# One head pair's keys and queries in each step, an earlier row maximum in odd steps, and the second norm's two rows in two steps

## What was changed

A piece q now makes, for one head pair j, the keys (3 matmuls) into the left half of the bank and the queries (12 matmuls) into the right half. Both halves are written out by one copy and one subtraction, through a view of the arena in which the key region and the query region are the two values of one index. The order of the matmuls, not their number, is changed: 15 in each step. On VectorE, in odd steps the row maximum stands right behind the reciprocal, ahead of the residual update of steps 3 and 7. The second norm of a group writes one row in step 2 and one in step 3, ahead of the lowering of the piece, where it wrote both rows at the end of step 2.

```diff
+        kq = halves(arena[:, k_at:2 * q_at - k_at]).rearrange("p (j r) -> p j r", j=2)
+        def kq_part(g, l, m):
+            at = (g % 2) * 4096 + l * 2048 + m * 256
+            return kq[:, :, at:at + 256]
...
                     wait(pe, pr_lo, q if q >= 6 else q - 1, 16, it)
                     if q in (0, 1):
                         pe.wait_ge(b_lo, 4 + 4 * q)
-                    if q == 1:
+                    if q == 0:
                         pe.wait_ge(kr_lo, 1)
                     if j == 0:
                         wait(pe, xT1_in[g % 2], 32 * (g // 2 + 1), 32, it)
-                    if j == 1:
                         wait(pe, ropeT_step, 5 * (g + 1), 10, it)
-                    for half in range(2):
-                        mp = 2 * (j // 2) + half
-                        cols = slice(mp * P, (mp + 1) * P)
-                        o = piece_bank(q)[:, half * 256:(half + 1) * 256]
-                        if j % 2 == 0:
-                            for n in range(3 * KT):
-                                t, (a, w) = n // 3, PASSES[n % 3]
-                                mm = pe.matmul(o, lhsT=B_w[:, a, t, cols], rhs=xT1[g % 2][:, w, t, :],
-                                               start=(n == 0), stop=(n == 3 * KT - 1))
-                        else:
-                            for n, (a, w) in enumerate(PASSES):
-                                mm = pe.matmul(o, lhsT=Kr_w[:, a, cols], rhs=kvT[g % 2][:, w, :],
-                                               start=(n == 0), stop=(n == 2))
+                    cols = slice(j * P, (j + 1) * P)
+                    for n, (a, w) in enumerate(PASSES):
+                        pe.matmul(piece_bank(q)[:, 0:256], lhsT=Kr_w[:, a, cols], rhs=kvT[g % 2][:, w, :],
+                                  start=(n == 0), stop=(n == 2))
+                    for n in range(3 * KT):
+                        t, (a, w) = n // 3, PASSES[n % 3]
+                        mm = pe.matmul(piece_bank(q)[:, 256:512], lhsT=B_w[:, a, t, cols], rhs=xT1[g % 2][:, w, t, :],
+                                       start=(n == 0), stop=(n == 3 * KT - 1))
                     mm.then_inc(pr_mm, 1)
...
-                    if q == 9:
-                        act.wait_ge(b_mm, 4)
-                    act.copy(dst[:, HI, jp, :],
+                    act.copy(kq_part(g, HI, j),
                              piece_bank(q)[:, :].rearrange("p (m n) -> p m n", m=2)).then_inc(pr_hi, 1)
...
                 links(*((1,) if m == 0 else ()))
+                if k % 2 == 1:
+                    row_max(k + 6, it)
                 if k % 4 == 3 and within(k // 4, NB):
...
                     dve.scalar_tensor_tensor(out=x1[b % 4], in0=o_bank[b % 2][:, :], scalar=tanh_sb[:, 0:1],
                                              in1=x1[b % 4], op0=ALU.mult, op1=ALU.add).then_inc(x1_done, 1)
-                if k % 2 == 1:
-                    row_max(k + 6, it)
...
                 if k % 2 == 0:
                     row_max(k + 6, it)
+                if m in (2, 3):
+                    norm_2(m - 2, g2, g1, it)
                 q = k + 12
...
-                    lower(dst[:, LO, jp, :], piece_bank(q)[:, :].rearrange("p (m n) -> p m n", m=2),
-                          dst[:, HI, jp, :]).then_inc(pr_lo, 1)
+                    lower(kq_part(g, LO, j), piece_bank(q)[:, :].rearrange("p (m n) -> p m n", m=2),
+                          kq_part(g, HI, j)).then_inc(pr_lo, 1)
...
                 if m == 1:
                     norm_1(g1, it)
-                if m == 2:
-                    norm_2(g2, g1, it)
...
-            def norm_2(g2, g1, it):
+            def norm_2(s, g2, g1, it):
                 if within(g2, NG):
+                    b = 2 * g2 + s
                     wait(dve, rsqrt_step, RSQRT_OPS * (g1 + 1), 2 * RSQRT_OPS, it)
-                    for s in range(2):
-                        b = 2 * g2 + s
-                        wait(dve, xn2_lo, b - 1, 4, it)
-                        wait(dve, l2_mm, b - 1, 4, it)
-                        dve.tensor_scalar(xn2[:, s, :], x1[b % 4], mean_var[:, s, 0:1], rstd[:, s:s + 1],
-                                          ALU.subtract, ALU.mult).then_inc(xn2_ready, 1)
+                    wait(dve, xn2_lo, b - 1, 4, it)
+                    wait(dve, l2_mm, b - 1, 4, it)
+                    dve.tensor_scalar(xn2[:, s, :], x1[b % 4], mean_var[:, s, 0:1], rstd[:, s:s + 1],
+                                      ALU.subtract, ALU.mult).then_inc(xn2_ready, 1)
```

More of the change, by code:

```diff
@@ L101, in build @@
         BM_region = arena[:, bm_at:taken[0]]
+        k_at = taken[0]
         k_region = words(2 * NPAIR * 512)
@@ L104, in build @@
         Kr_w = halves(words(H * R)).rearrange("p (l n) -> p l n", l=2)
+        q_at = taken[0]
         q_region = words(2 * NPAIR * 256)
@@ L904, in upper_piece @@
                     g, j = q // 8, q % 8
-                    jp = slice(2 * (j // 2), 2 * (j // 2) + 2)
-                    dst = (qT, kT)[j % 2][g % 2]
-                    if q == 9:
-                        act.wait_ge(b_mm, 4)
-                    act.copy(dst[:, HI, jp, :],
+                    act.copy(kq_part(g, HI, j),
                              piece_bank(q)[:, :].rearrange("p (m n) -> p m n", m=2)).then_inc(pr_hi, 1)
```

## The program it belongs to

```python
# attention, 16 heads, rank R = 64
q_hk    = (layernorm(x) @ Wq.T).reshape(b, s, 16, 128)
q_big   = einsum('bshk,hkq->bshq', q_hk, w_kc_q)
kv_rope = kv_c * cos + rotate_half(kv_c) * sin
q_r     = einsum('bshq,hqr->bhsr', q_big, W_qr)      # queries
k_r     = einsum('bld,hdr->bhlr', kv_rope, W_kr)     # keys
attn    = softmax(einsum('bhsr,bhlr->bhsl', q_r, k_r))
ctx_c   = einsum('bhsl,bld->bhsd', attn, kv_rope)
out     = einsum('bhsd,hkd->bshk', ctx_c, w_kc_kv).reshape(b, s, 2048) @ Wo.T
x       = x + tanh(g_xattn) * out
# feed-forward on layernorm(x): 8 experts, top 2, each token at most 1280 places an expert,
# plus a shared MLP of width 1408
x       = x + tanh(g_ffn) * (routed(layernorm(x)) + shared(layernorm(x)))
```

## The kernel as it stood

| | |
|---|---|
| median of 3 runs | 2029.69 us (2027.64 to 2030.72) |
| profiled execution, own time | 2027.22 us |
| profiled execution, span | 2025.4 us |
| granted TensorE clock, mean | 0.984 |
| TensorE busy | 1915.3 us (95%) |
| VectorE busy | 871.0 us (43%) |
| ScalarE busy | 666.0 us (33%) |
| GpSimd busy | 715.9 us (35%) |
| line 632, query pieces, 1536 matmuls | 195.4 us, 288 ns each |
| line 583, output product, 1473 matmuls | 338.9 us, 379 ns each |

### Profiler output for the unedited kernel

How to read it: one execution, slowest core, us unless ns; L and a number is a source line. 1 busy time by engine, 2 the same in 40 slices (tenths; PEclk the granted TensorE clock), 3 DMA queues, 4 the chain that set the end, 5 groups by cost and what they waited for, 6 DMA issues and landing times.

```text
span 2025.4 us, 32045 instructions
## 1 busy us (share of the span) xinstructions
PE 1915.3 (95%) x11801; PEld 1070.0 (53%) x11972; DVE 871.0 (43%) x1674; ACT 666.0 (33%) x1905; POOL 715.9 (35%) x779
## 2 busy tenths in 40 slices
PE   7799999999999988899999999999999999999999
PEld 7455555555555555444445555555554444444444
DVE  5655555555555555446642222222223433233243
ACT  5655555555555555522012222222210000000000
POOL 5655555555555565610023333343302110110101
PEclk9899999999999999999999999999999999999999
DMA  9445544444444555451329999999943522221202
GB/s 297 115 102 102 102 102 99 105 102 102 102 102 102 110 123 117 102 137 46 106 65 203 235 248 222 213 219 218 207 101 125 114 73 49 77 83 27 78 19 86
DMA packets 427300, 250.01 MB, mean 123 GB/s; under 512 B 360369, under 2 KB 366257, under 8 KB 427185
## 3 DMA queue, kind: packets, MB, share of 16 engines
q1 hardware_dynamic: 415664, 210.61, 44.5%
q0 software_dynamic: 11520, 37.76, 6.7%
HBM read 113.02 MB, written 48.23 MB: 80 GB/s over the span
## 4 chain that ended last, share of the span: by engine, by line
PE 56%; DVE 14%; issue 11%; ACT 9%; POOL 6%; DMA 2%; SPq 1%; DVEq 0%; POOLq 0%; ACTq 0%
PE score L725 11%; PE o L815 8%; PE score L804 7%; PE p_bank L725 5%; PE m_bank L725 5%; PE o L737 5%; ACT arena L892 5%; DVE arena L1015 4%; PE p_bank L804 4%; PE m_bank L804 4%; PE c_bank L737 3%; PE t_bank L737 3%; DVE arena L1090 3%; POOL arena L1384 2%; DVE arena L1141 1%
## 5 line engine op out<-in xcount | busy, mean ns | idle before, releaser
L583 PE MATMUL o<-arena 128*128 128x512 bf16 x1473 | 338.9, 379 | 4.7 <-DVE arena L1015 1.0
L892 ACT ACTIVATE arena<-score,arena 128x128 f32<-128x128 f32 x512 | 181.5, 367 | 268.7 <-DVE arena L1090 268.7
L725 PE MATMUL score<-arena 128*128 128x512 bf16 x1037 | 235.9, 381 | 2.6 <-DMA arena<-xn_d 1.3
L583 PEld LDWEIGHTS o<-arena 128*128 128x128 bf16 x1536 | 150.3, 99 | 155.0 <-DVE arena L1015 1.7
L1379 POOL TENSOR_TENSOR arena<-arena 128x512 bf16<-128x512 f32 x128 | 150.2, 1174 | 208.7 <-ACT arena L845 206.0
L632 PE MATMUL p_bank<-arena 128*128 128x256 bf16 x1536 | 195.4, 288 | 0.9 <-DVE arena L1015 0.9
L725 PEld LDWEIGHTS score<-arena 128*128 128x128 bf16 x1056 | 103.7, 98 | 128.1 <-issue 3.1
L632 PEld LDWEIGHTS p_bank<-arena 128*128 128x128 bf16 x1536 | 153.7, 103 | 32.9 <-DVE arena L1015 1.6
L1470 POOL TENSOR_TENSOR arena<-arena 128x1088 bf16<-128x1088 f32 x32 | 71.9, 2248 | 274.9 <-ACT arena L922 274.9
L815 PE MATMUL o<-arena 128*128 128x512 bf16 (+1 forms) x681 | 160.0, 379 | 2.0
L1015 DVE TENSOR_TENSOR arena<-arena 128x512 bf16<-128x512 f32 (+2 forms) x219 | 152.4, 705 | 17.1 <-ACT arena L932 5.0
(11 more groups left out here) (161 smaller groups left out, 2739.8 us busy)
## 6 DMA issues: line engine op xcount, KB each, us to landing
xrow_d<-arena SPq DMA_DIRECT2D x80, 256.0 KB, 3.7
arena<-w_expert SPq DMA_DIRECT2D x32, 544.0 KB, 5.3
arena<-w_shared SPq DMA_DIRECT2D x22, 384.0 KB, 3.5
arena<-x SPq DMA_DIRECT2D x16, 512.0 KB, 4.1
arena<-x SPq DMA_DIRECT2D x32, 256.0 KB, 4.2
x_d<-arena SPq DMA_DIRECT2D x32, 256.0 KB, 2.4
xn_d<-arena SPq DMA_DIRECT2D x32, 256.0 KB, 2.2
arena<-x_d SPq DMA_DIRECT2D x8, 1024.0 KB, 6.5
```

Source lines behind the costliest of these rows:

```text
L583: mm = pe.matmul(o_bank[b % 2][:, :], lhsT=cT[u % 2][:, a, h, :], rhs=M_w[:, w, head_of(hg, h), :], start=(hg == 0 and n == 0), stop=(hg = ...
L725: mm = pe.matmul(dst[:, :], lhsT=wsh[m][:, a, col:col + P], rhs=xs[g % 2][:, w, t, :], start=(n == 0), stop=(n == 3 * KT - 1))
L892: mm = act.activation(prob[:, u % 4, h, :], score_bank[u % 2][:, h * S:(h + 1) * S], ACT.Exp, bias=neg_max[:, u % 4, h:h + 1], accum_out=d ...
```

## Expected

TensorE was taken as the engine nearly always busy in attention. About 2 us of stall plus 1.67 us of clock made 3.7, discounted to 3.2 us, times 16 groups, 51 us: predicted 1979 us, range 1956 to 2010.

## Timing with the edit

New time over old: 0.9726, so faster.

The changed kernel takes 1973.97 us (median of 4 runs, 1970.99 to 1975.02) against 2028.93 us of the kernel before in the same comparison: a ratio of 0.9726, 95% interval 0.9709 to 0.9743, or 55 us less. The profiled execution took 1973.14 us, with a span of 1971.3 us and a mean granted clock of 0.995, where it was 0.984. Of all executions behind the ratios in this document one is left out: it took 4788.94 us, of a kernel (the pieces alone) whose five others took 2013.35 to 2020.72 us.

The account below looks back on a forecast made before the run.

Parts of the forecast that it names:

- The scores of step 4 wait on a chain that begins with a late row maximum: Attention phase, once every eight steps: scores start 3.64 us late; row maximum, held 3.48 us, queues behind norm rows and residual.
- The stall lowers the clock, and a shorter one may give back 1.67 us a group: 24 query matmuls behind the step 4 stall take 4.46 us against 2.79; shorter stalls may no longer lower the clock.
- 3.7 us, less some groups where the clock still falls: Sum per group in attention: about 2 us of stall plus 1.67 us of clock, discounted to 3.2 us.
- The second norm row, 0.92 us, goes ahead of the lowering of the piece: VectorE's queue: 2.56 us leave the way, but this row now precedes that step's piece lowering, net about 1.6 us.
- Up to 0.7 us more, since the residual update of step 7 also leaves the chain: VectorE's queue in step 7: moving the residual gains up to 0.7 us beyond the net of about 1.6 us.
- The odd piece, that of step 3, may wait 1.3 us for the one bank: TensorE in step 3: wait for the one piece bank grows from 0.28 to 1.3 us; step 4's stall shrinks to about one.
- Two stalls a group may each lower the clock, and the time be about 2040 us: Strongest opposing case: stalls at odd piece and scores cost 1.67 us each, norm row returns the rest; slower 0.06.
- The gain is that of 16 equal groups: Attention phase: 3.2 us won per group, times 16 groups, gives 51 us.
- 2 us of stall a group: TensorE in attention: forecast stall saving per group, from net about 1.6 us and up to 0.7 us more.

## Afterwards

### Why the prediction was right

The prediction was 1979 us, in a range of 1956 to 2010, and the time is 1974 us. The mechanism forecast is the one found, a late row maximum in VectorE's queue and a clock fall behind the stall, but one of its steps failed and others were mis-sized, and the number is near partly by luck.

**The main cause of the 55 us is VectorE's order in steps 2 and 3 of a group, not the balanced pieces.** With VectorE's order alone changed the kernel takes 1971.05 us (ratio 0.9724), with the balanced pieces alone (keys and queries of one head pair in each step) 2019.54 us (0.9946), with all of it 1973.97 us (0.9726). Of the two parts of this order the norm rows weigh more: the changed kernel takes 2002.47 us with them together again and 1983.7 us with the row maximum behind the residual again. The cause works in two ways. First, TensorE's idle time in a group falls from 3.90 us (0.26 ahead of the piece of step 3 and 3.64 ahead of the scores of step 4) to 1.65 us (0.95 and 0.70). Second, the clock no longer falls behind the stall. In the ten groups from about 167 us on, 35.7 us are won: 10 times 2.29 us, the difference of the shortest groups (49.17 less 46.88), is 22.9 us, and the remaining 12.8 us are the eight groups in which the clock fell before and the none in which it falls now.

Point by point:

- *The scores of step 4 wait on a chain that begins with a late row maximum.* Right. The row maximum at 516.57 us reads scores that TensorE made in step 2, and stood behind two norm rows and the residual. With it put back behind the residual the scores stall 1.36 us, with the norm rows put back 1.99 us, with both left as now 0.70 us. In the kernel before, the scores that it reads, and the lowerings of the context and of the piece in step 3:

```profile
505.94 0.84 PE L610 MATMUL score<-arena 64*128 64x128 bf16 x24
...
519.29 0.69 DVE L1015 TENSOR_TENSOR arena<-t_bank,arena 128x512 bf16<-128x512 f32 x1 [2.05 <-ACT arena L852]
...
519.90 0.68 DVE L1015 TENSOR_TENSOR arena<-p_bank,arena 128x512 bf16<-128x512 f32 x1
```

- *The stall lowers the clock, and a shorter one may give back 1.67 us a group.* Right, and sized too simply. The forecast counted the fall in every group of before; it was there in 8 of ten, and after the change in none of ten. The same idle time of 3.64 us was followed by a granted clock of 1.00 in the groups that begin at 370 and 622 us, and by 0.72 over six microseconds in that at 571 us. The step "3.7 us, less some groups where the clock still falls" thus had the discount on the wrong side: some groups had no fall to spare in the kernel before. The average came near: 1.2 us of clock a group forecast, 1.28 us measured over the ten.
- *The second norm row, 0.92 us, goes ahead of the lowering of the piece.* The row is there, but the size was wrong: it takes 0.54 us, and the lowering begins 1.06 us after that of the context where it began 0.61 us after it, so 0.45 us was put back. The 0.92 us were half of the 1.84 us that the pair took, and the halves are not equal: the first row took 1.38 us, beside a subtraction of GpSimd (513.88 to 515.19 us), and the second 0.53 us. In the new places the rows have next to no such overlap, and all of them from 160 to 650 us take 0.53 to 0.54 us.
- *Up to 0.7 us more, since the residual update of step 7 also leaves the chain.* This step failed. With the residual put back ahead of the row maximum in steps 3 and 7, a group is 0.76 us longer (47.64 less 46.88), and 0.66 us of that is the wait of step 4. Step 7 is worth at most 0.1 us: no wait of TensorE for VectorE stands behind it until that of step 3, which grows by 0.07 us.
- *The odd piece, that of step 3, may wait 1.3 us for the one bank.* It waits 0.95 us. It costs nothing by itself: without the balanced pieces this wait is gone, and the one of the scores is 1.68 us in place of 0.70.
- *Two stalls a group may each lower the clock, and the time be about 2040 us.* It did not happen: two stalls of 0.95 and 0.70 us left the clock at 1.00 in all ten groups. With the pieces alone, stalls of 1.02 and 2.65 us were followed by a fall in six of ten, so the risk was real. The terms given for it do not add up to the 2040 us.
- *The gain is that of 16 equal groups.* The last groups gain more and the start gives some back. From the eleventh of these scores to the first matmul of the shared MLP it is 188.7 us in place of 204.4, 15.7 us less. Two of the stalls there were 5.02 us long before, behind norm pairs of 3.22 us that ran beside GpSimd's splitting of the shared weights. Against this, the first scores of the ten groups start 1.8 us later than before (168.62 against 166.78 us). The traces put this on the balanced pieces: with them these scores start at 167.95 to 169.41 us in all four kernels that have them, and with VectorE's order alone at 165.28 us (one execution of each). What in the pieces costs it was not traced.

That the sum came so near is partly luck. It had 2 us of stall a group, from 1.6 us (too small, as the row put back was counted double) and part of the up to 0.7 us of step 7 (which is at most 0.1 us); these two errors cancel, and a group without a fall is 2.29 us shorter. With the clock it is 3.57 us a group over the ten against 3.2 us forecast.

### What to carry to other kernels

When the busiest engine stalls once in a period, follow the chain back through the in-order queues until an instruction whose inputs were long ready; what stands ahead of it in its queue is the price, and each such item can be sized by the distance from its start to the next. Size merged items one by one: the pair of 1.84 us here was 1.38 and 0.53 us. Moving work into a gap in which that engine waits anyhow removes it altogether, while evening out the lengths of the busiest engine's own steps hardly changed the period here (49.17 to 48.94 us when done alone): with the new order in place it split one wait of 1.68 us into 0.95 and 0.70 us. Count a clock fall behind a stall as part of the stall's price, but look in how many periods it really is there.

### What the runs showed of the hardware

**The same VectorE instruction takes 2.6 times as long beside a GpSimd subtraction.** A row of the second norm (128x512 f32 in and out) takes 0.53 to 0.54 us alone. In the kernel before, the first row of a pair starts beside a GpSimd subtraction (513.88 to 515.19 us) and takes 1.38 us, and the second, which starts when that is done, 0.53 us. In the last groups, beside a GpSimd subtraction of 128x768 and a second one, the rows take 1.93 and 1.38 us. The shortest, median and longest row (ns) in each of the two stretches, then the timeline of the second stretch:

```profile
L1141 DVE TENSOR_SCALAR arena<-arena x2: 534/958/1382, 514.1 to 515.4; 128x512 f32<-128x512 f32 x2
L1141 DVE TENSOR_SCALAR arena<-arena x2: 1375/1651/1927, 715.6 to 717.5; 128x512 f32<-128x512 f32 x2
```

The timeline:

```profile
715.63 3.22 DVE L1141 TENSOR_SCALAR arena<-arena 128x512 f32<-128x512 f32 x2
715.63 1.64 POOL L1442 TENSOR_TENSOR arena<-arena 128x768 bf16<-128x768 f32 x1 [3.92 <-ACT arena L914]
717.23 1.34 POOL L1379 TENSOR_TENSOR arena<-arena 128x512 bf16<-128x512 f32 x1
```

The pair ends 0.28 us after the second neighbour, as the first row at 514.08 us ends 0.27 us after its own. The Trainium skill, in "GPSIMD Engine Reference", Key points, says that GpSimd shares its SBUF interfaces with VectorE and that contention arises with VectorE instructions in a two-port mode or with two SBUF inputs. The trace agrees as far as it goes: the norm row slows down, with one tensor input; in which mode it ran the trace does not show. GpSimd's own subtraction takes 1.31 us in that place against 1.16 us elsewhere in the same group, but in the changed kernel it takes 1.30 us there with no norm row beside it, so this is no sign of the norm row. In the changed kernel, with the rows in their new places, no slow row is left from 160 to 650 us, but neither engine's work was taken away in a run, so contention as the reason is argued and not shown.

**The clock falls behind equal stalls in some groups and not in others.** In the kernel before, the stall of 3.63 to 3.64 us is followed by a granted clock of 1.00 at 370 and 622 us and by 0.72 at 571 us, and in that with the pieces alone one of 2.65 us by 0.72 at 567 us and by 1.00 at 518 us. The windows of the kernel before:

```profile
369.97:375.97 6.00, 5.95 (x61) 4.45 (x63) 3.06 (x7) 3.92 (x16) 2.98 (x4) 1.00 0.90 201
571.57:577.57 6.00, 5.95 (x54) 4.57 (x56) 1.81 (x5) 2.26 (x11) 1.77 (x2) 0.72 0.68 206
622.43:628.43 6.00, 5.94 (x61) 4.46 (x63) 3.06 (x7) 3.92 (x16) 2.98 (x4) 1.00 0.92 186
```

The falls in ten groups, with the idle time of a group: 8 with 3.90 us in the kernel before; 6 with 3.67 us with the pieces alone; 3 with 2.91 us in the changed kernel with the two norm rows together again; none with 2.38 us with the row maximum put back behind the residual, with 1.65 us in the changed kernel, and with 1.68 us with VectorE's order alone. The length of an idle stretch is not all, though: at the first matmul of the shared MLP the kernel before waited only 1.30 us, and the clock was 0.72 over the next six microseconds. The Trainium skill, in "TensorE: Matmul & The Clock Gate", Part 1, says that the gate follows how busy the array has been recently, and that one kernel has a different number of matmuls at the lower clock from run to run. The order of these counts agrees with the first. The second is seen from group to group of one execution here, and from run to run too: with the pieces alone the mean granted clock was 0.985 in an execution with a span of 2018.9 us and 0.988 in one of 2011.5 us.
